# Expert steps of two batches placed in the second attention, and expert outputs summed by GpSimd

## The diff under test

`MOE` is split: `ADD1` (5 steps: gates, output projection and residual) stays where `MOE` was, and the remaining 26 steps of batches 0 and 1 go into second attention 1 (steps -1 to 79) and 2 (steps -1 to 26, ahead of the 57 that are there). `LNA` of batch 3 goes from first attention 2 into steps 97 to 105 of second attention 1. Second attention 3 and the tail keep their steps. For all four batches the eight pieces of a tile are added by POOL in three halving additions of 512, 256 and 128 columns, and after every second tile POOL gates and adds 256 columns to `x`; DVE's reductions and gating are gone. The expert loads move: batch 0's and 1's to the head of second attention 1 and 2 on SP, ahead of the stores of the sums and the stacks; the last one ahead of the stacks of batch 3.

```diff
-MOE = (["mod1", "ctxT0", "ctxT1", "wo1_0", "wo1_1", "~lnd_a", "~lnd_b", "lnd0", "lnd1", "lg", "~lg", "~best1", "~best2", "~coef"]
+ADD1 = ["mod1", "ctxT0", "ctxT1", "wo1_0", "wo1_1"]
+MOE = (["~lnd_a", "~lnd_b", "lnd0", "lnd1", "lg", "~lg", "~best1", "~best2", "~coef"]
        + [f"ex{n}" for n in range(2 * T)] + ["~moe"])
...
     if 2 <= a < B:
-        steps += [(s, a - 2) for s in MOE]
+        steps += [(s, a - 2) for s in ADD1]
     if 0 <= a < B:
         steps += [(s, a) for s in MOD0]
-    if 1 <= a <= B:
-        steps += [(s, a - 1) for s in MOD_ATTN + prep_of(a - 1)]
-    if a == B + 1:
-        steps += [(s, B - 1) for s in VALUES1]
-    if a > B:
-        steps += [(s, a - 3) for s in MOE]
-    if a + 1 < B:
+    if 1 <= a < B:
+        steps += [(s, a - 1) for s in MOD_ATTN + PREP]
+    if a + 1 < B - 1:
         steps += [(s, a + 1) for s in LNA]
     return steps
+
+def late_chain_of(b):
+    if b == B:
+        return [(s, B - 1) for s in ADD1 + MOE]
+    if b == B - 1:
+        return [(s, b) for s in VALUES1] + [(s, b - 1) for s in ADD1 + MOE]
+    if b == B - 2:
+        return [(s, b - 1) for s in MOE] + [(s, b + 1) for s in MOD_ATTN + prep_of(b + 1)]
+    return [(s, b - 1) for s in MOE] + [(s, b + 2) for s in LNA]
...
+def late_steps_of(b):
+    steps = late_chain_of(b)
+    if b == B - 1:
+        return spread(steps, 1 - LEAD, 90)
+    cut, first, last = (len(MOE), 29, STEPS1 - 1) if b == B - 2 else (len(MOE), 97, 113)
+    return {**spread(steps[:cut], -1, first - 1 if b == B - 2 else 84), **spread(steps[cut:], first, last)}
...
             def second_attention(b):                       # SP
                 last = NP * (b + 2) - 1
                 if b < B - 1:
+                    if b:
+                        load_experts(b + 1)
                     sums_store(last)
...
+            def experts_out(m):                            # POOL
+                x = xs3[m % 3]
+                for t in range(T):
+                    pv = prod[:, t % 4, :, :]
+                    done = 2 * (T * m + t)
+                    read_out(pool, (f"ex{2 * t + 1}", m))
+                    pool.tensor_tensor(pv[:, 0:4, :], pv[:, 0:4, :], pv[:, 4:8, :], ALU.add).then_inc(sem("halved"), 1)
+                    pool.wait_ge(sem("halved"), done + 1)
+                    pool.tensor_tensor(pv[:, 0:2, :], pv[:, 0:2, :], pv[:, 2:4, :], ALU.add).then_inc(sem("halved"), 1)
+                    pool.wait_ge(sem("halved"), done + 2)
+                    pool.tensor_tensor(moe[:, t, :], pv[:, 0, :], pv[:, 1, :], ALU.add).then_inc(sem("moe"), 1)
+                    if t % 2:
+                        two = slice(t - 1, t + 1)
+                        r = T // 2 * m + t // 2
+                        pool.wait_ge(sem("moe"), T * m + t + 1)
+                        pool.tensor_tensor(moe[:, two, :], moe[:, two, :], mod1[:, 1, :]..., ALU.mult).then_inc(sem("gated"), 1)
+                        pool.wait_ge(sem("gated"), r + 1)
+                        pool.tensor_tensor(x[:, two, :], x[:, two, :], moe[:, two, :], ALU.add).then_inc(sem("x_final"), 1)
...
-                def gather_up(t):                          # DVE
-                    read_out(dve, (f"ex{2 * t + 1}", m))
-                    dve.tensor_reduce(moe[:, t, :], prod[:, t % 4, :, :].rearrange("p e d -> p d e"), AX, ALU.add).then_inc(sem("moe"), 1)
...
-                for r in range(T // 2):
-                    two = slice(2 * r, 2 * r + 2)
-                    link(tt(moe[:, two, :], moe[:, two, :], mod1[:, 1, :]..., ALU.mult))
-                    tt(x[:, two, :], x[:, two, :], moe[:, two, :], ALU.add).then_inc(sem("x_final"), 1)
```

More of the change, by code:

```diff
@@ L185, with spread @@
 SLOT_STEPS = [slots_of(a) for a in range(B)]
-def late_steps_of(a, first, last):
-    steps = chain_of(a)
+def spread(steps, first, last):
     banked = sum(step[0][0] != "~" for step in steps)
@@ L200, in late_steps_of @@
     return at
-LATE_STEPS = {B - 2: late_steps_of(B, 29, STEPS1 - 1), B - 1: late_steps_of(B + 1, 1 - LEAD, 90)}
+def late_steps_of(b):
[4 more added lines that the diff above has]
+    return {**spread(steps[:cut], -1, first - 1 if b == B - 2 else 84), **spread(steps[cut:], first, last)}
+LATE_STEPS = {b: late_steps_of(b) for b in range(1, B)}
 USES1 = [uses_of_pairs1(b) for b in range(B)]
@@ L662, in chain @@
                 if 2 <= a < B:
-                    yield from moe_side(a - 2)
+                    yield from ADD1
                 if 0 <= a < B:
@@ L710, in second_attention, with straight @@
                         stack_group(b, g)
-                    if b + 2 < B:
-                        load_weights(last + 2)
-            def straight(a):
-                for _ in chain(a):
+            def straight(steps):
+                for _ in steps:
                     pass
@@ L723, in _ @@
             load_weights(1)
-            straight(-1)
+            straight(chain(-1))
             for a in range(B):
@@ L1377, in pair, with straight @@
                             step1(a - 1, k)
-            def straight(a):
-                for _ in chain(a):
-                    if a > B:
-                        for _ in range(3):
-                            mm(bank[6][:, :], ones_bf[:, :], q_bf[:, 0:HALF])
-            straight(-1)
+            def straight(steps, filler=False):
+                for _ in steps:
+                    for _ in range(3 if filler else 0):
+                        mm(bank[6][:, :], ones_bf[:, :], q_bf[:, 0:HALF])
+            straight(chain(-1))
             for k in range(FIRST_STEPS):
@@ L1394, in _ @@
                     sums(NP * (a + 1) - 1)
-                    steps = chain(B)
+                    steps = late_chain(a - 1) if a >= 2 else None
                     for k in range(-1, STEPS1):
@@ L1403, in _ @@
             ctx_last(B - 2)
-            steps = chain(B + 1)
+            steps = late_chain(B - 1)
             for k in range(-LEAD, STEPS1):
@@ L1484, in moe_side @@
                     yield f"ctxT{c}"
-                for s in ("wo1_0", "wo1_1", "~lnd_a", "~lnd_b"):
-                    yield s
+                yield "wo1_0"
+                yield "wo1_1"
+            def moe_side(m, hT):
+                yield "~lnd_a"
+                yield "~lnd_b"
                 for c in range(C):
@@ L1495, in moe_side @@
                 act.wait_ge(sem("coef"), 2 * (m + 1))
-                stacks_loaded(act, m + 1 if m < B - 2 else B)
+                for part in ("qh", "qm", "ql", "kh"):
+                    act.wait_ge(sem("scratch_" + part), 16 * min(m + 2, B))
                 for n in range(2 * T):
@@ L1514, in mod_side @@
                     yield f"lnb{c}"
-                if b:
-                    act.wait_ge(sem("x_final"), T // 2 * min(b, B - 2))
+                if b >= 2:
+                    act.wait_ge(sem("x_final"), T // 2 * (b - 1))
                 for c in range(C):
```

145 lines of the change are left out of this document (91 added, 54 removed).

## The program it belongs to

```python
h = _layernorm(x) * (1 + ca) + sa
x = x + ga * _L0_attn_ref(h, ...)      # "first attention": causal, 16 heads of 64
h = _layernorm(x) * (1 + cb) + sb
x = x + gb * _L0_ffn_ref(h, ...)       # picks 127 tokens a batch, a small transformer on them, scatters back
h = _layernorm(x) * (1 + ca) + sa      # (sa .. gb now of the second block)
x = x + ga * _L1_attn_ref(h, ...)      # "second attention": 16 heads of 8, with rotary positions
h = _layernorm(x) * (1 + cb) + sb
x = x + gb * _L1_ffn_ref(h, ...)       # mixture of 8 experts, top 2 of them weighted

# _L1_ffn_ref
logits = x @ router_w.T; probs = softmax(logits); topk_vals, topk_idx = top_k(probs, 2)
topk_w = topk_vals / (topk_vals.sum(-1, keepdims=True) + 1e-06)
out = ((expert_out[topk_idx] + topk_vals) * topk_w).sum(over the two)   # expert_out: 8 matrices of 128x128
```

## Baseline

| what | us |
|---|---|
| median of three runs | 2829.76 |
| the three runs | 2811.2, 2829.76, 2833.65 |
| the profiled execution | 2816.37 |
| its span, first to last instruction | 2814.6 |
| mean granted TensorE clock | 0.909 of full speed |

### Profiler output for the unedited kernel

How to read it: one execution, slowest core, us unless ns; L and a number is a source line. 1 busy time by engine, 2 the same in 40 slices (tenths; PEclk the granted TensorE clock), 3 DMA queues, 4 the chain that set the end, 5 groups by cost and what they waited for, 6 DMA issues and landing times.

```text
span 2814.6 us, 39562 instructions
## 1 busy us (share of the span) xinstructions
PE 2214.5 (79%) x14757; PEld 902.1 (32%) x14757; DVE 1678.5 (60%) x2893; ACT 1276.4 (45%) x2289; POOL 702.8 (25%) x490
## 2 busy tenths in 40 slices
PE   3989998898777778897777778979887677567776
PEld 2434443444221133354322124335432222121112
DVE  3454457456667456655667745674576866477734
ACT  1433333333367635332336773523335466447662
POOL 1655554343300023343330003433350000000000
PEclk9999998999999899898889999989998898779988
DMA  2000010011110000100110000100011100200000
GB/s 76 15 22 22 22 35 22 12 33 38 43 34 1 4 11 16 42 17 26 48 50 20 1 11 4 46 17 12 27 54 38 38 1 16 71 20 1 8 1 8
DMA packets 81199, 69.14 MB, mean 25 GB/s; under 512 B 46672, under 2 KB 62800, under 8 KB 80496
## 3 DMA queue, kind: packets, MB, share of 16 engines
q1 hardware_dynamic: 81008, 66.60, 8.5%
HBM read 57.58 MB, written 8.98 MB: 24 GB/s over the span
## 4 chain that ended last, share of the span: by engine, by line
PE 60%; DVE 23%; ACT 8%; issue 5%; SPq 3%; DMA 1%; ACTq 0%; DVEq 0%
PE banks L821 58%; DVE pmax L2267 5%; ACT ring L1689 4%; DVE part_max L1867 3%; SPq L647 2%; DVE ntmp L1816 1%; ACT room L1504 1%; PE banks L960 1%; DVE room L2025 1%; DVE h L1835 1%; DVE ntmp L1771 1%; DVE stats L1823 1%; DVE oT L1888 1%; ACT oT L1419 1%; DVE kT L1862 1%
## 5 line engine op out<-in xcount | busy, mean ns | idle before, releaser
L785 POOL TENSOR_TENSOR p_sum<-p_sum,ring 128x1024 f32<-128x1024 f32 (+3 forms) x320 | 549.3, 1716 | 862.4 <-PE banks L821 467.3
L2267 DVE TENSOR_REDUCE pmax<-banks 128x2 f32<-128x1024 f32 x512 | 608.4, 1221 | 183.8 <-PE banks L821 181.5
L1867 DVE TENSOR_REDUCE part_max<-banks 128x2 f32<-128x1024 f32 (+3 forms) x384 | 366.2, 958 | 355.3 <-PE banks L821 352.5
L821 PE MATMUL banks<-ring,v 128*9 128x512 f32 (+4 forms) x2816 | 575.3, 596 | 0.0
L821 PE MATMUL banks<-qT,kT 64*128 64x512 f32 (+4 forms) x2048 | 473.4, 526 | 86.7 <-DVE pmax L2267 51.7
L1689 ACT ACTIVATE ring<-banks 128x512 f32<-128x512 f32 x768 | 415.8, 595 | 205.2 <-PE banks L821 204.0
L1461 ACT ACTIVATE ring<-banks 128x1024 f32<-128x1024 f32 (+3 forms) x320 | 245.6, 767 | 453.3 <-PE banks L821 451.9
L821 PE MATMUL banks<-oT 64*128 64x512 bf16 x1024 | 189.9, 410 | 125.0 <-ACT ring L1689 92.6
L821 PEld LDWEIGHTS banks<-qT,kT 64*128 64x128 f32 (+1 forms) x2048 | 147.2, 169 | 370.4 <-issue 129.4
L821 PE MATMUL banks<-p_sum,v 128*9 128x512 f32 (+1 forms) x768 | 219.8, 650 | 38.4 <-DVE oT L1888 36.9
L821 PE MATMUL banks<-k_bf,q_bf 64*128 64x512 bf16 (+3 forms) x768 | 133.5, 342 | 60.5 <-DVE part_max L1867 59.7
(11 more groups left out here) (268 smaller groups left out, 2588.9 us busy)
## 6 DMA issues: line engine op xcount, KB each, us to landing
inv_bc<-softmax_inverses SPq DMA_DIRECT2D x64, 256.0 KB, 4.0
w_qk<-in_L_attn_w_qkv SPq DMA_DIRECT2D x64, 64.0 KB, 2.1
low<-in_L_ffn_attention_mask SPq DMA_DIRECT2D x4, 1024.0 KB, 6.0
stage<-rope_constants SPq DMA_DIRECT2D x4, 1024.0 KB, 4.8
x_b<-in_L_attn_x SPq DMA_DIRECT2D x4, 512.0 KB, 5.2
w_v<-in_L_attn_w_qkv SPq DMA_DIRECT2D x32, 64.0 KB, 2.1
stage<-in_L_ffn_w SPq DMA_DIRECT2D x8, 256.0 KB, 6.1
out<-x_b SPq DMA_DIRECT2D x16, 128.0 KB, 1.8
```

The source lines that it names most:

```text
L785: pool.tensor_tensor(sv, sv, ring0[SLOT[m]][:, :, 0:HALF - lo], ALU.add).then_inc(sem("added"), 1)
L821: return pe.matmul(dst, lhsT, rhs, start=start, stop=stop)
L1867: dve.reduce_max(part_max[:, :, t, c], banks[MAX_PAIR[m]][:, :, 0:w], AX).then_inc(sem("row_max"), 1)
L2267: dve.reduce_max(pmax1[:, :, g, t, c], banks[(0, 3)[USE1[b]["max", m] % 2]][:, :, :], AX).then_inc(sem("row_max1"), 1)
```

## Measured

The edit saved 0.83% of the run time.

The changed kernel takes a median of 2800.4 us over nine runs (2792.0 to 2803.45). The kernel before takes 2821.58 over its nine runs (2811.2 to 2833.65), of which the three shown above were the first. The ratio is 0.9917, with an interval of 0.9899 to 0.9935: 21 us less by the medians, which is within the 1% bound of the prediction, and inside its range. The forecast was 35 us less. The profiled execution took 2801.26 us with a span of 2799.5, so the two traces differ by 15.1 us; the profiled execution of before lies 5.2 us under the median of its nine runs, that of after 0.9 over its own.

A forecast was written before the change was run, and what follows sets the result against it. No single engine bounds it: chains of short items make PE, ACT and DVE wait in turn. −89 + 33 + 31 − 10 + 0 = −35 us, so 2788, between 2781 and 2795; forecast's range 2762 to 2808, eight in ten 2752 to 2822.

The forecast's parts named there:

- First attentions 2 and 3: Both first attentions, left with 64 steps, take 400.3 us each, together 89 us less; bounds 73 to 98.
- The bound by place, 73: Lower bound on the first attentions' gain: 32.5 and 30.8 from their first 28 items, `LNA` 7.0, load about 3.
- Second attention 1: Batch 0's `MOE` and `LNA` moved into this stage cost 33 us; bounds 15 and 42.
- the third that was taken off for the reductions: Second attention 1: sixteen expert steps priced 17.4 us, cut by a third for DVE's removed gating and reductions, to 12.
- Second attention 2: Batch 1's `MOE`, 26 steps moved into this stage, costs 31 us; bounds 20 and 46.
- Rival C: Second attention 2, steps −1 to 28: PE held in order, exponentials starve; 2.27 us a moved step, over 2858; chance 0.08.
- Second attention 3: Same steps without DVE's reductions and gating make this stage 10 us shorter; bounds 0 and 22.
- POOL: POOL's additions, 8.8 us a pair of tiles, stay hidden and keep up in the tail: 0, bounds −1 and +3.
- The wait of 0.28 a step: POOL's successive dependent additions stand 0.28 us apart, giving 2.2 us of waits in a pair of tiles.
- Rival D: POOL late: operations and waits half as long again, the tail grows by 13 us, so 2801; chance 0.04.
- Queues: Reordered loads on SP and waits for `x_final` cost nothing; at worst 4 us twice, some 5 if POOL lags.
- rival A: Moved steps cost as much in second attentions 1 and 2, 53 and 46 us: about 2822, no change; chance 0.18.

The follow-up runs named there:

- the last kernel above: The changed kernel with layer-norm DVE parts ahead, second attention 2 respaced, and an extra 512-column PE product a step from step 107 of second attention 3: 2764.3 us, ratio 0.9805.

## Review

### Why the prediction was partly right

**First attentions 2 and 3: the step that failed, by 11 of 89.** The prediction gave each 400.3 because 64 steps are one more than first attention 1 carries. The count was right, the place was not: first attention 1 starts its steps at slot 12 and 2 at slot 1. Its first pair takes 37.9, that of 2 takes 44.3 (windows over the exponentials of a first attention, changed kernel, columns as above: the first pairs of 2 and of 1, and the first 28 items of 2):

```profile
998.60:1042.90 44.30, 9.72 (x12) 0.93 0.13 41
358.40:396.30 37.90, 9.74 (x12) 1.00 0.09 21
998.60:1110.20 111.60, 21.88 (x27) 0.86 0.08 23
```

The 6.4 there are the whole difference between 403.9 and 398.0; that the early steps are their cause is read from the lists, and no run moves them. First attention 3, with the same steps, took 408.0 here, 410.3 with DVE's sums and 403.1 in the last kernel above; why it varies, no run tells. The bound by place, 73, was close to the 78 for another reason than it gave: the first 28 items went from 119.90 only to 111.60, not to 87, since the steps that stay moved up into the slots that came free, and 41 of the 49 us came behind them. (The 119.90 of the earlier trace rows holds 27 exponentials, as its row says, and the prediction reads it as 28; the 111.60 holds 27 too.)

**Second attention 1: right**, 32.6 for 33. The price read from second attention 3 held for the bursts (14.1 for 15.4). The thirteen expert steps between the 48th and the 160th exponential cost 10.1, or 0.78 each, and with DVE's sums they cost the same. So the price of 1.08 from second attention 3 did not hold, and the third that was taken off for the reductions was no part of it: that the two errors meet near 12 for sixteen steps is luck. `LNA` was under-sized, 8.9 for 6.

**Second attention 2: right in size**, 28.4 for 31. The prediction priced a step by its kind and by the stage. Rival C named the place where PE stands for DVE's norm with the score items behind it, and the trace shows it, at 6.34 and 8.13 us; its price of 2.27 a moved step was not reached (28.4 / 26 = 1.09). That the same 83 steps would go into 301.7 was in none of the cases: the place of a step decides as much as its kind and its stage, so the agreement in size is in part luck.

**Second attention 3: the other step that failed, by 12.5.** The prediction took 10 off, for the gating and the reductions on DVE. The gating was worth 6.2 for 7.0. The reductions, a third of the expert price, 5.8, of which 3.0 went into the 10, were worth nothing (107.9 for 108.0): the price of an expert step there is not DVE's. The first 48 exponentials took 2.6 more; over all kernels, with the same steps there, they take 57.7 to 61.1, the shortest at a granted clock of 0.83 and the longest at 0.79, and no run tells why. The other 6.2 are the granted clock at the stage's end, which the prediction took as it was, and named as what would make it wrong. The stage ended 2.5 longer, outside the bounds of this term, 0 to 22 less.

**POOL: right in its result, with a mis-sized term.** POOL is hidden, and the tail's end gained 0.9 (5.2 to 4.3 after ACT's last piece). The wait of 0.28 a step was read from an addition that waits for ACT as well, and was 0.08. Rival D falls: only with 2.6 us more a tile did POOL come late in the tail. On the Trainium skill's rule that GpSimd is about twice as slow as VectorE at such additions ("GPSIMD Engine Reference", section 4.1), the rows agree with its price (0.73 against 0.42 for 256 columns); the choice that follows from it is the dearer one here in second attentions 1 and 2, by 7.1 and 4.1 us, and the cheaper one in second attention 3, by 3.0.

**Queues: right.** In second attention 2 no wait of PE or ACT for POOL or for the stacks stands among the largest; those are for DVE and for each other.

**Which case.** By stage, the forecast. By the sum, −15 to −21 lies at the edge of its range of −15 to −60, and between it and rival A (no change): batch 0's move gains 16.7 in the traces (−49.3 + 32.6), batch 1's nothing (−28.7 + 28.4); POOL's part is in both, and with DVE's sums they are 9.8 gained and 3.4 lost. For batch 1 rival A's result is what happened, though not by its price: a step cost 1.09 where it went, not 1.76, and leaving first attention 3 gave back only 1.10. For batch 0 it was not. The measured time is inside the range of 2752 to 2822; faster by over 1% (28 us), which the forecast's 35 meant, was missed by 7; the interval of the ratio, 0.9899 to 0.9935, tells even the smaller gain from none.

What stays open: what makes the clock fall at the end of second attention 3, and which neighbour makes the later steps of second attention 2 cheap or dear between the 64th and the 96th exponential. PE waits there for DVE's norm, for maxima and for the picked tokens, at other steps in each placing, and the granted clock of the stretches differs with it; no run takes these apart.

### What to carry to other kernels

A price for a moved step holds for the placing that it was read from. In second attention 1 the sum by place (the head of the chain, the evenly spaced part, the end) came out to half a microsecond, one part of it by luck; in second attention 2 the same 83 steps took 330.7 or 301.7 by their places. An operation taken off an engine is worth something only where it stands in a block that others wait for: the spread reductions of 1.9 us were worth nothing in the two stages where this was read, and eight gating operations in a row some 6 us in each, which in one of them went again at a lower clock. Before steps are moved to another stage, or after it, try them at other places: such placing was worth 22 to 23 us here, the whole change 21. The DVE half of a norm ahead of the transposition that PE holds the line for was only some 2.5 of that at the head of second attention 2, and nothing in second attention 1.

### What the runs showed of the hardware

The granted clock of PE fell to 0.50 in a stretch of 17.0 us in which PE's records are busy for 13.02 us, and rose to 1.00 when one product of 512 columns was added to each step. More work for PE made the stage 8 us shorter; in another kernel the same stretch ran at 1.00 without it, in 11.30 us. Elsewhere the same 32 products took 6.90 us at 0.50 and 3.60 at 1.00, and whether they met the one or the other changed between two kernels with the same steps around them. POOL's additions that depend on each other follow in 0.08 us, and 128 columns take 0.457 us, 256 take 0.728, 512 take 1.268, the same beside a busy DVE as in the tail (512 columns 1.27 in second attention 2 and 1.26 there).
